# A decoder layer's routed slots: weights stationary in the up products, and identity products in TensorE's waits

**Trace summary.** The page is one execution under the profiler, slowest core; times in us unless marked ns, Lnnn a source line. Parts: engine busy times, 40 slices in busy tenths (PEclk is TensorE's granted clock), DMA queues, the critical chain, the costliest instruction groups (busy, mean ns, idle before and its releaser), DMA issues. The chain is left out here.

```text
span 1258.5 us, 26901 instructions
## 1 busy us (share of the span) xinstructions
PE 1038.6 (83%) x9614; PEld 667.2 (53%) x9615; DVE 788.0 (63%) x1891; ACT 494.1 (39%) x896; POOL 413.6 (33%) x520
## 2 busy tenths in 40 slices
PE   1467788878898888988889888888874889999995
PEld 1234455545555555555555555555452667777773
DVE  3643758656585865858657586675564985555552
ACT  3224263434526445253452634526321653223321
POOL 3100244242433424334243442434443233223221
PEclk9577899979999999999999999999887999999997
DMA  5121221343121131221213112120153722121110
GB/s 170 36 69 39 57 45 55 74 164 77 40 82 47 54 73 52 73 47 54 76 42 82 46 54 66 54 69 8 45 150 113 250 60 59 55 60 55 55 51 1
DMA packets 131279, 86.77 MB, mean 69 GB/s; under 512 B 43438, under 2 KB 118847, under 8 KB 131168
## 3 DMA queue, kind: packets, MB, share of 16 engines
q1 hardware_dynamic: 124912, 70.40, 20.0%
q0 software_dynamic: 6256, 14.86, 3.9%
HBM read 58.35 MB, written 27.51 MB: 68 GB/s over the span
## 5 line engine op out<-in xcount | busy, mean ns | idle before, releaser
L1017 ACT ACTIVATE ALL<-BANKS 128x512 f16<-128x512 f32 (+5 forms) x263 | 129.6, 506 | 259.7 <-PE BANKS L610 108.9
L1623 POOL TENSOR_TENSOR ALL<-ALL 128x2 f32<-128x2 f32 x48 | 34.6, 720 | 384.8 <-DVE ALL L1251 384.8
L1322 DVE TENSOR_REDUCE ALL<-BANKS 128x4 f32<-128x1024 f32 x128 | 151.4, 1218 | 12.1 <-PE BANKS L687 12.1
L839 PE MATMUL BANKS<-ALL 128*128 128x256 f16 (+1 forms) x1152 | 151.4, 279 | 6.4 <-DVE ALL L1439 2.7
L963 PE MATMUL BANKS<-ALL 128*128 x936 | 147.4, 314 | 1.3 <-DVE ALL L1561 1.3
L619 PE MATMUL BANKS<-ALL 128*128 128x256 f16 (+1 forms) x768 | 88.3, 269 | 59.7 <-DVE ALL L1268 23.9
L1068 ACT ACTIVATE ALL<-BANKS 128x1024 f32<-128x1024 f32 x128 | 129.3, 1028 | 20.2 <-PE BANKS L705 20.2
L839 PEld LDWEIGHTS BANKS<-ALL 128*128 128x128 f16 (+1 forms) x1152 | 106.5, 101 | 44.0 <-issue 17.3
L963 PEld LDWEIGHTS BANKS<-ALL 128*128 128x128 f16 x936 | 92.0, 98 | 47.0 <-issue 1.7
L619 PEld LDWEIGHTS BANKS<-ALL 128*128 128x128 f16 x768 | 63.2, 103 | 89.7 <-DVE ALL L1268 29.1
L1709 POOL DMA_INDIRECT out<-ALL x39 | 42.4, 1088 | 191.0 <-DVE ALL L1546 172.8
(11 more groups left out here) (175 smaller groups left out, 1813.6 us busy)
## 6 DMA issues: line engine op xcount, KB each, us to landing
ALL<-qk_parts SPq DMA_DIRECT2D x192, 64.0 KB, 2.2
ALL<-in_w SPq DMA_DIRECT2D x16, 704.0 KB, 6.8
qk_parts<-ALL SPq DMA_DIRECT2D x64, 128.0 KB
token_rows<-ALL SPq DMA_DIRECT2D x16, 512.0 KB, 2.8
ALL<-q_parts SPq DMA_DIRECT2D x96, 64.0 KB, 2.4
ALL<-in_w SPq DMA_DIRECT2D x8, 640.0 KB, 8.6
ALL<-in_x SPq DMA_DIRECT2D x16, 256.0 KB, 3.0
q_parts<-ALL SPq DMA_DIRECT2D x32, 128.0 KB, 1.9
```

What stands on the lines that cost most here:

```text
L839: last = mm(BANKS[0:r, 6 + k, n * S:n * S + S], (S1, S3)[n][w][:, c, f * P:f * P + r], xTp[xp][:, c, :], start=(m == c == 0), stop=(m == 2 ...
L1017: act.activation(dst, src, ACT.Copy, scale=scale).then_inc(sem_, 1)
L1322: v.tensor_reduce(m1.rearrange("p t (k g) -> p k t g", k=2)[:, :, :, g], score_banks(g).rearrange("p k (t s) -> p k t s", t=TT), AX.X, ALU ...
```

**Timings so far.**

| what | value |
|---|---|
| median of three runs | 1257.57 us |
| profiled execution: its own time | 1260.32 us |
| profiled execution: its span | 1258.5 us |
| TensorE products, busy | 1038.6 us (83%) |
| TensorE weight loads, busy | 667.2 us (53%) |
| VectorE / ScalarE / GpSimd, busy | 788.0 / 494.1 / 413.6 us |
| mean granted TensorE clock | 0.943 |

**Reference program.**

```python
# x_aD: 4096 tokens x 256; 8 experts, F = 704
scores_aE = x_aD @ router_DE
gates_Ea = sigmoid(top-1 of scores_aE, -inf elsewhere).T
routed_in_EaD = gates_Ea[:, :, None] * x_aD[None, :, :]
mid_EaF = silu(einsum('ead,edf->eaf', routed_in_EaD, w1_eDF)) * einsum('ead,edf->eaf', routed_in_EaD, w3_eDF)
routed_out_EaD = einsum('eaf,efd->ead', mid_EaF, w2_eFD)
out_aD = shared_aD + routed_out_EaD.sum(axis=0)
```

**Change tried.** The up products of a slot have the weights stationary and the 128 tokens moving, so their result has the middle dimension on the partitions, as the down products need it. The 704 middle columns of w1 and of w3 are five tiles of 128 and one of 64; the two tiles of 64 are stacked into one of 128, so there are 11 tiles of 6 products each. PSUM banks 0 to 5 are used in two sets of three, by the slot's parity. In the down products the last tile of 64 is stacked too, with the high part in one half of the partitions and the low part in the other, so that two products do for three. The weights are loaded and split in a layout that fits. On ScalarE and VectorE the work of a slot is cut into tiles 0 to 3 and tiles 4 and 5. Besides, `keep_warm(n)` multiplies the identity n times into bank 7 at five places in iterations 1 and 2, and once ahead of the slots.

```diff
+            def keep_warm(n):
+                for _ in range(n):
+                    mm(BANKS[:, 7, 0:P], ident, ident, start=True, stop=True)
...
+                if i == 1:
+                    keep_warm(28)
                 on(B, stacks_ready)
...
+                if i == 1:
+                    keep_warm(7)
                 on(B, row_ready, mrow1)
...
+                if i == 2:
+                    keep_warm(3)
                 on(C, row_ready, mrow2)
...
+                if i == 1:
+                    keep_warm(9)
+                if i == 2:
+                    keep_warm(3)
                 on(B, x1_T)
...
             pe.wait_ge(ff_free[0], NB * 4)
+            keep_warm(24)
...
-            def slot_up(q, e, first, bank, full):
-                for n in range(2):
+            def up_tile(q, e, out_, at):
+                for m, (w, xp) in enumerate(TERMS):
+                    for k in range(KD):
+                        last = mm(out_, experts[:, bass.ds(e + (w * EW + k * 2 * F + at), P)],
+                                  gTp[xp][:, q.ring % 2, k, :], start=(m == k == 0), stop=(m == 2 and k == KD - 1))
+                return last
+
+            def slot_up(q, e):
+                for n, full in enumerate((h1_full, h3_full)):
+                    for f in range(4):
+                        last = up_tile(q, e, slot_bank(q, n)[:, f * P:f * P + P], n * FM + f * P)
+                    last.then_inc(full, 1)
+                for n, at in enumerate((HI4, FM + HI4, TAIL)):
+                    last = up_tile(q, e, slot_bank(q, 2)[:, n * P:n * P + P], at)
+                last.then_inc(h5_full, 1)
+
+            def slot_down(q, e):
+                at_least(pe, y_ready, q.s)
+                par = q.ring % 2
+                for f in range(FT - 1):
+                    if f in (0, 4):
+                        pe.wait_ge((lo_a, lo_b)[f // 4], q.s + 1)
                     for m, (w, xp) in enumerate(TERMS):
-                        for k in range(KD):
-                            last = mm(BANKS[:, bank + n, 0:FH], gTp[xp][:, q.ring % 2, k, :],
-                                      experts[:, bass.ds(e + (w * EW + first + k * F + n * FH), FH)],
-                                      start=(m == k == 0), stop=(m == 2 and k == KD - 1))
-                last.then_inc(full, 1)
-
-            def slot_midT(q):
...
+                        mm(BANKS[:, 7, 0:D], midp2[xp][:, par, f, :],
+                           experts[:, bass.ds(e + (w * EW + 2 * W1 + f * D), D)], start=(f == m == 0), stop=False)
+                for w in range(2):
+                    last = mm(BANKS[:, 7, 0:D], midp2[0][:, par, FT - 1, :],
+                              experts[:, bass.ds(e + (w * EW + 2 * W1 + (FT - 1) * D), D)], start=False, stop=(w == 1))
                 last.then_inc(y_full, 1)
...
-                if before.exists:
-                    slot_midT(before)
-                if q.exists:
                     plain_wait(pe, expert_split, splits)
                     pe.wait_ge(gt_free, q.s + 1)
-                    at_least(pe, u_done, q.s)
-                    slot_up(q, e, 0, 0, h1_full)
-                    slot_up(q, e, W1, 2, h3_full)
+                    at_least(pe, mid_a, q.s - 1)
+                    at_least(pe, mid_b, q.s - 1)
+                    slot_up(q, e)
...
# ScalarE
             def step(q):
-                if q.of(-1).exists:
-                    slot_midT(q.of(-1))
                 if q.exists:
-                    slot_tanh(q)
+                    slot_tanh_a(q)
+                    slot_hi(q, 0, 4, mid_a, hi_a)
+                    slot_tanh_b(q)
                 e = SPLIT_AFTER.get(q.s) if isinstance(q.s, int) else None
                 if e is not None:
                     expert_high(act, e, (0,))
                 if q.of(1).exists:
                     slot_xT(q.of(1))
+                if q.exists:
+                    slot_hi(q, 4, 6, mid_b, hi_b)
                 if e is not None:
                     expert_high(act, e, (1, 2))
...
# VectorE
             def step(q):
-                if q.of(-1).exists:
-                    slot_midT(q.of(-1))
-                if isinstance(q.s, int) and q.s - 1 in SPLIT_AFTER:
-                    expert_low(v, SPLIT_AFTER[q.s - 1], (2,))
+                e = SPLIT_AFTER.get(q.s) if isinstance(q.s, int) else None
                 if q.exists:
-                    slot_u(q)
+                    slot_mid_a(q)
+                    slot_lo_a(q)
+                    slot_u_b(q)
                 if q.of(1).exists:
                     slot_xT(q.of(1))
+                if q.exists:
+                    slot_mid_b(q)
+                if e is not None:
+                    expert_low(v, e, (0,))
+                if q.exists:
+                    slot_lo_b(q)
                 if q.of(-1).exists:
                     slot_y(q.of(-1))
-                if isinstance(q.s, int) and q.s in SPLIT_AFTER:
-                    expert_low(v, SPLIT_AFTER[q.s], (0, 1))
+                if e is not None:
+                    expert_low(v, e, (1, 2))
```

More of the change, by code:

```diff
@@ L49 @@
 NSLOT = (NTOK + NE * (P - 1)) // P
-FH = F // 2
+FM = (FT - 1) * P
+TAIL = 2 * FM
+HI4 = 4 * P
 PAD_ROW = NTOK
@@ L207, in decoder_layer @@
         gTp = [part([P, 2, KD, P], F16) for _ in range(2)]
[L208 to L211, removed]
+        u2, mid2 = (part([P, FT, P]) for _ in range(2))
+        midp2 = [part([P, 2, FT, P], F16) for _ in range(2)]
         y2 = part([P, RING, D])
@@ L309, in decoder_layer @@
         expert_hi, expert_split = sem("experts_high_parts"), sem("experts_split")
-        gt_hi, mt_hi = sem("slot_xT_high_part"), sem("slot_midT_high_parts")
+        gt_hi = sem("slot_xT_high_part")
         consts, tables = sem("constants_made"), sem("tables_made")
@@ L346, in decoder_layer @@
         gt_full, gt_free = sem("slot_xT_full"), sem("slot_xT_free")
-        h1_full, h3_full = sem("slot_h1_full"), sem("slot_h3_full")
-        t_done, u_done, mid_done = sem("slot_tanh"), sem("slot_u"), sem("slot_mid")
-        mt_full, mt_free = sem("slot_midT_full"), sem("slot_midT_free")
+        h1_full, h3_full, h5_full = sem("slot_h1_full"), sem("slot_h3_full"), sem("slot_last_tiles_full")
+        t_a, t_b = sem("slot_tanh_first_tiles"), sem("slot_tanh_last_tiles")
+        u_a, u_b = sem("slot_u_first_tiles"), sem("slot_u_last_tiles")
+        mid_a, mid_b = sem("slot_mid_first_tiles"), sem("slot_mid_last_tiles")
+        hi_a, hi_b = sem("slot_mid_high_first_tiles"), sem("slot_mid_high_last_tiles")
+        lo_a, lo_b = sem("slot_mid_split_first_tiles"), sem("slot_mid_split_last_tiles")
         y_full, y_ready = sem("slot_y_full"), sem("slot_y_ready")
@@ L420, in load_expert @@
         def load_expert(eng, e):
[L421 to L435, removed]
+            def rows(weights, n0, n1):
+                return weights.rearrange("(k p) n -> p k n", p=P)[:, :, n0:n1]
+            up = raw[e][:, 0:2 * W1].rearrange("p (k n) -> p k n", k=KD)
+            for n, w in enumerate((w1[e], w3[e])):
+                eng.dma_start(up[:, :, n * FM:n * FM + FM], rows(w, 0, FM)).then_inc(expert_in[e], 16)
+                eng.dma_start(up[:, :, TAIL + n * FR:TAIL + n * FR + FR], rows(w, FM, F)).then_inc(expert_in[e], 16)
@@ L437, in decoder_layer, with slot_bank @@
+            eng.dma_start(raw[e][:, 2 * W1:EW - D].rearrange("p (k n) -> p k n", n=D),
+                          rows(w2[e, 0:FM, :], 0, D)).then_inc(expert_in[e], 16)
+            for r in (0, FR):
+                eng.dma_start(raw[e][r:r + FR, EW - D:EW], w2[e, FM:F, :]).then_inc(expert_in[e], 16)
+        def slot_bank(q, n):
+            return BANKS[:, 3 * (q.ring % 2) + n, :]
         THIRDS = 3
+        EXPERT_IN = 16 * 7
         def expert_third(e, n):
-            for rows_, a, b in (((P, 0, W1),), ((P, W1, 2 * W1),), ((P, 2 * W1, EW - D), (FR, EW - D, EW)))[n]:
-                at = 2 * EW * e
-                yield raw[e][0:rows_, a:b], experts[0:rows_, at + a:at + b], experts[0:rows_, at + EW + a:at + EW + b]
+            a, b = ((0, W1), (W1, 2 * W1), (2 * W1, EW))[n]
+            at = 2 * EW * e
+            return raw[e][:, a:b], experts[:, at + a:at + b], experts[:, at + EW + a:at + EW + b]
@@ L445, in expert_high @@
         def expert_high(act, e, thirds=range(THIRDS)):
             for n in thirds:
[L447 to L450, removed]
+                act.wait_ge(expert_in[e], EXPERT_IN)
+                w, hi, _ = expert_third(e, n)
+                act.activation(hi, w, ACT.Copy).then_inc(expert_hi, 1)
         def expert_low(v, e, thirds=range(THIRDS)):
@@ L453, in expert_low @@
             for n in thirds:
-                v.wait_ge(expert_in[e], 64)
+                v.wait_ge(expert_in[e], EXPERT_IN)
                 v.wait_ge(expert_hi, THIRDS * e + n + 1)
-                for w, hi, lo in expert_third(e, n):
-                    ins = v.tensor_tensor(lo, w, hi, ALU.subtract)
+                w, hi, lo = expert_third(e, n)
```

(59 more changed lines are left out.)

**Predicted.** The prediction took TensorE to set the slot stage's pace, with the other engines' chain close behind, at 6.1 us a slot. Terms of -17, +2, -2 and -4 summed to -21, so 1237 us, range 1222 to 1258.

**Effect.** Run time went up by 9.9%.

The changed kernel takes 1381.67 us (median of 4 runs, 1379.25 to 1384.23) against 1258.17 us for the kernel before (median of 4 too): a ratio of 1.0987, 95% interval 1.0959 to 1.1016. It is 123 us slower; 21 us faster had been forecast.

A forecast was written before the change was run, and what follows sets the result against it.

The forecast's parts named there:

- 31 slots gain 0.55 us each: -17: Slot stage: about 31 slots gain 0.55 us each, a slot taking 6.1 us instead of 6.68; -17 us in all.
- TensorE sets the pace of the slot stage: Slot stage before the change: TensorE's starts fill 6.68 us a slot with no idle time, so TensorE sets the pace.
- A pair of load and product with 128 columns takes 56 ns: Up products of a slot: 66 pairs at an estimated 56 ns take 3.72 us, +0.14 us.
- The rival: Up products: pairs with register addresses start only every 90 ns, a slot takes 8.2 us, about 1298 us; chance of slower 0.15.
- no middle transposition, one product fewer: a slot of 6.0 us: TensorE's slot: middle transposition gone, -0.71 us, one of 18 down products gone, -0.12 us, leaving 6.0 us.
- The chain on the other engines turns round in about 6 us: Slot stage: tanh, two products and two splittings on two other engines turn round in about 6 us, so 6.1 was taken.
- The first eight slots: +2: First eight slots: no gain, six also carry VectorE's splitting of an expert, and VectorE gets slightly more work; +2 us.
- The end (-2): End of the slot stage: the last slot loses a transposition and its wait, -2 us.
- the identity products (-4): Second and third iteration: identity products fill TensorE's waits, where the granted clock averaged 0.64; -4 us.

**Why the prediction was wrong.**

**The main cause.** The changed kernel is slower because TensorE's sequencer, and no longer its array, sets the pace of a slot. With weights stationary, the block that changes with every product is the one addressed through a register, and a slot has to make 44 such addresses for its up products, where pieces of 352 moving columns needed 16. Each address costs the sequencer 0.124 us. With the addresses fixed and everything else as after the change, the kernel took 1286.9 us (1.0182 of the kernel before on the same chip) instead of 1381.67 (1.0987); with 33 addresses instead of 44 a slot took 8.63 us instead of 9.99, which is 0.124 us for each.

**The term "31 slots gain 0.55 us each: -17" is the step that failed.** Between the starts of the last 30 slots the changed kernel lost 97.7 us: 292.8 instead of 195.1, or 3.4 us a slot. With the addresses fixed this stretch took 206.0 us, and with one of three register loads taken out as well 186.4. What the sum left out is the work of TensorE's sequencer, as the next paragraphs show.

**"TensorE sets the pace of the slot stage" was right, but for its array only.** Start distances without idle time (6.68 us a slot) show that the array was full; they don't show how near the next limit was. 28 address operations, three register loads of 0.76 us and six short records made some 6.4 us of hidden work on the sequencer, under 6.68. The prediction took the array down to 6.0 us and didn't ask what the sequencer would need: 9.8 us. By this count even the 28 addresses of before would have kept a slot above 6.0 us.

**"A pair of load and product with 128 columns takes 56 ns" was right of the array and wrong of the kernel.** With fixed addresses 66 pairs took 3.68 us, 55.8 ns each. In the changed kernel the pairs came 86 ns apart on average. The row of 77 columns from which the 56 ns were worked out had constant addresses, so it could not show this price. The Trainium skill, "TensorE: Matmul & The Clock Gate", section "Wait — 56ns, not 53.3ns?", gives 55.6 ns from start to start at 128 columns and full clock. The trace with fixed addresses agrees (55.8). The Trainium skill, "TensorE: Matmul & The Clock Gate", section "Back-to-back issue gap", gives about 81 ns for a sustained stream of loads and products at 128 columns. Here 66 such pairs in a row stayed at 55.8 ns, so the measurement decides.

**The rival was the right one, and too cheap.** The way to slower that had been named (a pair with a register address can't start every 56 ns but only every 90, 1298 us, chance of slower 0.15) met the average spacing of 86 ns almost exactly, but by luck: no working stood behind the 90, and at full clock the 86 are a mix of pairs 124 ns apart, where an address is made, and pairs 56 ns apart, where it isn't. (Its terms as written add up to about 1300 us, and 6.68 less 6.1 is 0.58 and not the 0.55 of the forecast; neither matters beside 1381.67.) It missed two things. The cost is in making the address and not in loading from it: with 11 addresses made and all 66 loads still through a register, the pairs came 55.9 ns apart. And a sequencer that is the limit gets no lead, so all its other work shows: in the changed kernel TensorE idles for 0.47 us ahead of the down products and 1.40 us ahead of the up products, where before there was no idle time at all.

**The term "no middle transposition, one product fewer: a slot of 6.0 us" could not be had.** Even with fixed addresses a slot took 7.08 us. The register loads, once made while the array was still busy, stood in front of the up products: in the trace with fixed addresses the sequencer gets past the 66 pairs when 49 of them have started (1152.54 us), and its 12 addresses, three loads and short records then last until 1156.89, while the array's last product starts at 1155.49. With one of the loads taken out a slot took 6.41 us.

**"The chain on the other engines turns round in about 6 us" was not contradicted** past the splitting, as far as the runs reach: the shortest slots, the last six with one load less, came 6.16 to 6.24 us apart. The slots with a splitting of weights are another matter, that of the next paragraph.

**"The first eight slots: +2" was a term of the sum that was mis-sized.** In the changed kernel the first nine slots took 89.7 us, against 69.3 before: +20.4. With fixed addresses they still took 82.7, so 13.4 us of it is not the addresses'. The trace of that kernel shows why. In a slot in which VectorE and ScalarE also split an expert's weights (VectorE, ScalarE and TensorE):

```profile
1019.29 3.28 DVE L461 TENSOR_TENSOR ALL<-ALL 128x1408 f16<-128x1408 f32 x2
1019.88 0.58 ACT L1218 ACTIVATE ALL<-BANKS 128x512 f32<-128x512 f32 x1
...
1022.50 0.68 DVE L1561 SCALAR_TENSOR_TENSOR ALL<-ALL,BANKS 128x512 f32<-128x512 f32 x1
...
1024.78 1.37 ACT L454 ACTIVATE ALL<-ALL 128x1408 f16<-128x1408 f32 x1
...
1026.44 0.42 DVE L1607 TENSOR_TENSOR ALL<-BANKS,ALL 128x256 f16<-128x256 f32 x1 [0.67 <-ACT ALL L1035]
...
1027.08 0.69 PE L982 MATMUL BANKS<-ALL 128*128 128x128 f16 x5 [3.02 <-DVE ALL L1607]
```

The tanh is done at 1020.46, but VectorE is in two splitting passes until 1022.5; from there the new order of its work needs until 1026.86 to reach the next slot's low part (L1607), with a pass of ScalarE (L454) in between, and the up products wait for it: here TensorE's semaphore record lasts 2.00 us instead of 0.05, until 1026.91. A slot takes 10.3 us there, against 8.2 before. I had counted VectorE's busy time and not the order of its work. This part is read from traces; no run took it apart.

**The end (-2) and the identity products (-4).** The end gave -1.0. In the changed kernel no gain from the identity products can be seen: the first slot's up products started 5.0 us later than before the change, in traces whose starts spread from 968.8 to 982.1 us. The identity products alone made the kernel before 4.7 us faster (ratio 0.9953), the size that was forecast, but that is luck as far as the traces show: some 1.4 us of it is the first slot, which started at the full clock (5.51 us to the next start instead of 6.93), and hardly any can be seen in the iterations that the forecast was worked out for. Where the rest comes from stays open.

**What to carry to other kernels.**

Before more and shorter instructions are put on an engine, count what its sequencer does for each: an address made from a register is an instruction of its own, and here it cost more (0.124 us) than the 128 columns that it fetched weights for (0.056 us). Where the operand that is chosen at run time is cut in small blocks, let it be the one of which an instruction takes the largest piece, or look for an order of the products in which one address serves several (no run tried such an order, and it may not be enough: with all six products of a tile on one block at one address, the kernel still took 1.0206 of the time before the change). An engine without idle time in the trace can still have a sequencer close behind it: look at how far register work starts ahead of the product that uses it, and be wary where idle time is put down to "issue", or to an instruction whose wait had already been met.

**What the runs showed that I had not expected.**

- An operation on a register (46 ns in its record) holds back the pair behind it: the commonest distance from one to the next is 0.124 us in the traces of all seven kernels, and it is the same where the array was at 2.4 GHz and stood idle.
- A load of a register with its range check takes 0.76 us of the sequencer. Three per slot were hidden before; with the 66 pairs ahead of them, taking out one gave 0.67 us a slot.
- The granted clock of the array fell in the changed kernel: past the splitting it averaged 0.94, against 1.00 in the kernel before. With fixed addresses it was 1.00 again, though TensorE's products were busy for much the same share (172 of 207 us, and 239 of 293 in the changed kernel), so idle time alone does not explain it, and the cause stays open. It cost nothing here: six slots at 0.83 took as long as the next six at 1.00.

```profile
1063.00:1356.00 293.00, 239.27 (x2465) 195.21 (x2465) 124.99 (x291) 66.85 (x174) 55.81 (x56) 0.94 0.12 36
```

```profile
1038.00:1233.00 195.00, 193.68 (x1452) 141.40 (x1450) 104.82 (x203) 59.59 (x145) 55.81 (x56) 1.00 0.19 54
```

(Windows of the changed kernel and of the kernel before: length, then busy time of TensorE's products and loads, VectorE, ScalarE and GpSimd, granted clock, DMA share, GB/s.)
